# A conditioned S5 block on one core: Lambda's rows turned by one transpose, C's table ahead of the carry, and another order of gelu, states and feed-forward within a turn

## What was changed

Lambda's three vectors land on three partitions of one tile (log_step and Lam_im issued by SyncE, Lam_re by ScalarE's queue, ahead of the condition) and one transpose turns all three, instead of three small matmuls with a wait for log_step alone; VectorE copies them once, and one warming matmul stands there instead of three. The matmul that makes C's table stands in front of the first carry. In every turn gelu of tile 1 comes before the second norm, both states before the scaling of w, and the feed-forward of tile 2 before w's transpose (before, turns 4 and 5 had the first two the other way round, and all turns but the second had the third the other way round). Ahead of the loop VectorE does the second state of chunk 2 and half of chunk 4's statistics before the shift of w of chunk 1.

```diff
-        lam_rows = sb("lam_rows", [1, 3, 4, P])
+        lam_rows = sb("lam_rows", [3, 4, P])
...
 def _(sp):
-            load_lam(log_step, 2, log_step_landed)
-            load_lam(Lam_im, 1, lam_landed)
-            load_lam(Lam_re, 0, lam_landed)
+            for k, source in ((2, log_step), (1, Lam_im)):
+                sp.dma_start(lam_rows[k:k + 1, :, :], lam_row(source)).then_inc(lam_landed, 16)
             load_x(0)
...
 def _(dve):
             dve.wait_ge(lam_in_psum, 1)
-            link(dve.tensor_copy(lam[:, 2:3], p_t1[:, 2:3]))
+            link(dve.tensor_copy(lam[:, :], p_t1[:, 0:3]))
...
-            dve.wait_ge(lam_in_psum, 2)
-            note(dve.tensor_copy(lam[:, 0:2], p_t2[:, 0:2]))
...
             state(2, 0)
             scale_direct_w(1)
+            state(2, 1)
+            raw_stats_of(0, 4, [0, 1])
             shift_direct_w(1)
-            state(2, 1)
...
-            raw1(4)
+            raw_stats_of(0, 4, [2, 3])
...
                     state(i + 2, 0)
-                if i + 1 < NC - 1 and i not in (2, 3):
-                    scale_w(i + 1)
                 if i >= 2 and i + 2 < NC:
                     state(i + 2, 1)
-                if i in (2, 3):
+                if i + 1 < NC - 1:
                     scale_w(i + 1)
...
 def _(act):
+            act.dma_start(lam_rows[0:1, :, :], lam_row(Lam_re)).then_inc(lam_landed, 16)
             act.dma_start(cond_sb[:, :], cond).then_inc(cond_landed, 16)
...
                 gelu(0, i)
-                if i <= 3:
-                    gelu(1, i)
+                gelu(1, i)
                 if i + 1 < NC - 1:
                     norm2(i + 1)
-                if i >= 4:
-                    gelu(1, i)
                 if i + 3 < NC:
                     norm1(i + 3)
                 gelu(2, i)
...
 def _(pe):
-            pe.wait_ge(log_step_landed, 16)
-            pe.matmul(p_t1[:, 2:3], lam_rows[:, 2, :, :].rearrange("o g p -> o (g p)"), ones[0:1, 0:1],
-                      start=True, stop=True).then_inc(lam_in_psum, 1)
-            warm(p_c, 3)
-            pe.wait_ge(lam_landed, 32)
-            for k in range(2):
-                last = pe.matmul(p_t2[:, k:k + 1], lam_rows[:, k, :, :].rearrange("o g p -> o (g p)"),
-                                 ones[0:1, 0:1], start=True, stop=True)
-            last.then_inc(lam_in_psum, 1)
+            pe.wait_ge(lam_landed, 3 * 16)
+            turn(p_t1[:, 0:3], lam_rows[:, :, :].rearrange("k g p -> k (g p)"), 3).then_inc(lam_in_psum, 1)
+            warm(p_c, 1)
...
             state_inputs(0)
-            state_carried(0)
             pe.wait_ge(cT_plain_ready, 1)
             pe.wait_ge(q_table_ready, 1)
             pe.matmul(p_y[0][:, 2 * D:3 * D], q_table[:, :, :].rearrange("k g p -> k (g p)"), cT[:, :],
                       start=True, stop=True).then_inc(cT_in_psum, 1)
+            state_carried(0)
...
                 hidden(2, i)
                 hidden(3, i)
-                if i == 2:
-                    feed_forward(2, i)
-                    turn_w(i + 1)
-                else:
-                    turn_w(i + 1)
-                    feed_forward(2, i)
+                feed_forward(2, i)
+                turn_w(i + 1)
```

More of the change, by code:

```diff
@@ L163, in conditioned_s5_block @@
         x_landed = [sem(f"x_landed{c}") for c in range(NC)]
-        log_step_landed, lam_landed, b_landed, c_landed = (sem("log_step_landed"), sem("lam_landed"), sem("b_landed"),
-                                                           sem("c_landed"))
+        lam_landed, b_landed, c_landed = sem("lam_landed"), sem("b_landed"), sem("c_landed")
         cond_landed, wmod_a_landed, wmod_landed = sem("cond_landed"), sem("wmod_a_landed"), sem("wmod_landed")
@@ L218, in steps, with lam_row @@
             return ap.rearrange("p (s d) -> p s d", s=STEPS)
+        def lam_row(source):
+            return source.rearrange("(o g p) -> o g p", o=1, g=1).broadcast_to([1, 4, P])
         block = ctx.enter_context(nc.Block())
@@ L226, in load_x @@
                   .then_inc(x_landed[c], 16)
-            def load_lam(source, k, landed):
-                sp.dma_start(lam_rows[:, k, :, :], source.rearrange("(o g p) -> o g p", o=1, g=1)
-                             .broadcast_to([1, 4, P])).then_inc(landed, 16)
-            load_lam(log_step, 2, log_step_landed)
-            load_lam(Lam_im, 1, lam_landed)
-            load_lam(Lam_re, 0, lam_landed)
+            for k, source in ((2, log_step), (1, Lam_im)):
+                sp.dma_start(lam_rows[k:k + 1, :, :], lam_row(source)).then_inc(lam_landed, 16)
             load_x(0)
```

## The computation

```python
mod = t @ Wm + bm                                   # six tables of 128 x 128, from the condition t
shift_a, scale_a, gate_a, shift_ff, scale_ff, gate_ff = split(mod, 6)
u = layernorm(y) * (1 + scale_a) + shift_a
Lam_bar = exp((Lam_re + 1j * Lam_im) * exp(log_step))          # 32 complex states
Bu = u @ (((Lam_bar - 1) / Lam)[:, None] * (B_re + 1j * B_im)).T
xs[l] = Lam_bar * xs[l - 1] + Bu[l]                 # the scan over the 32 steps
y = y + gate_a * (2 * (xs @ (C_re + 1j * C_im).T).real + D_diag * u)
scale_c, shift_c = split(t @ Wc + bc, 2)
v = (layernorm(y) * (1 + scale_c) + shift_c) * (1 + scale_ff) + shift_ff
out = y + gate_ff * (gelu(v @ W1 + b1) @ W2 + b2)
```

## The kernel as it stood

| what | value |
|---|---|
| median of 3 runs (lowest, highest) | 106.27 us (104.92, 107.07) |
| the profiled execution's own time | 104.86 us |
| its span | 103.1 us |
| busy share: PE, weight load, VectorE, ScalarE, GpSimd | 95%, 82%, 75%, 53%, 63% |
| chain that ended last: PE, GpSimd, VectorE, ScalarE, DMA | 53%, 20%, 11%, 6%, 3% |
| PE idle in the records, waiting for w's shift on GpSimd | 0.8 us, once |
| granted TensorE clock, mean | 1.0 of full |

### Its profile

How to read it: one execution, slowest core, us unless ns; L and a number is a source line. 1 busy time by engine, 2 the same in 40 slices (tenths; PEclk the granted TensorE clock), 3 DMA queues, 4 the chain that set the end, 5 groups by cost and what they waited for, 6 DMA issues and landing times.

```text
span 103.1 us, 2061 instructions
## 1 busy us (share of the span) xinstructions
PE 97.5 (95%) x667; PEld 84.1 (82%) x667; DVE 77.2 (75%) x301; ACT 54.4 (53%) x121; POOL 65.0 (63%) x118
## 2 busy tenths in 40 slices
PE   5999899999999999979999999998999999999990
PEld 5887488986777989678978897987898989888880
DVE  5299987998997999999495968957695489807072
ACT  0604927992565252873955495459537352373600
POOL 2975497648594998799979887896959604000000
PEclk9999999999999999999999999999999999999999
DMA  1678980000000000200200020011001100020202
GB/s 31 142 230 244 283 327 20 6 3 3 0 0 0 0 6 3 102 0 0 102 0 6 0 102 0 0 42 66 0 0 56 45 0 0 10 102 0 102 25 76
DMA packets 4537, 5.51 MB, mean 53 GB/s; under 512 B 872, under 2 KB 2350, under 8 KB 4527
## 3 DMA queue, kind: packets, MB, share of 16 engines
q1 hardware_dynamic: 4108, 5.18, 15.3%
q10 hardware_dynamic: 290, 0.20, 0.7%
q0 software_dynamic: 128, 0.00, 0.1%
HBM read 3.29 MB, written 2.10 MB: 52 GB/s over the span
## 4 chain that ended last, share of the span: by engine, by line
PE 53%; POOL 20%; DVE 11%; ACT 6%; DMA 3%; issue 3%; SPq 2%; POOLq 0%; DVEq 0%; ACTq 0%
PE p_y L1026 17%; POOL rstd L286 6%; PE p_t L875 5%; PE p_h L991 5%; PE p_h L995 4%; PE p_h L992 4%; DMA x_sb<-in_x_dram 3%; ACT n L784 3%; POOL x_shifted L301 3%; POOL w L354 2%; POOL skip L318 2%; POOL skip_part L309 2%; PE p_bc L926 2%; PE p_bc L911 2%; DVE raw_stats L446 2%
## 5 line engine op out<-in xcount | busy, mean ns | idle before, releaser
L799 ACT ACTIVATE h<-p_h,b_col 128x512 f32<-128x512 f32 x32 | 21.6, 686 | 26.7 <-PE p_h L995 23.5
L1026 PE MATMUL p_y<-w_sb,h 128*128 128x128 f32 x232 | 30.8, 277 | 0.4 <-ACT h L799 0.3
L1026 PEld LDWEIGHTS p_y<-w_sb,h 128*128 128x128 f32 x232 | 28.2, 192 | 1.6 <-ACT h L799 1.3
L286 POOL TENSOR_TENSOR rstd<-var_eps,minus_half 128x4 f32<-128x4 f32 x16 | 16.7, 1045 | 0.2
L774 ACT ACTIVATE n<-x_sb,norm_bias,rstd 128x128 f32<-128x128 f32 x32 | 13.2, 488 | 1.6 <-POOL norm_bias L291 1.6
L991 PE MATMUL p_h<-v_hi,w_lo 128*128 128x512 f32 x28 | 12.3, 440 | 0.0
L992 PE MATMUL p_h<-v_hi,w_hi 128*128 128x512 f32 x28 | 11.0, 394 | 0.0
L995 PE MATMUL p_h<-v_lo,w_hi 128*128 128x512 f32 x28 | 11.0, 394 | 0.0
L784 ACT ACTIVATE n<-y,norm_bias,rstd 128x128 f32<-128x128 f32 x20 | 8.2, 483 | 2.3 <-POOL norm_bias L291 2.3
L280 POOL TENSOR_SCALAR var_eps<-mean_var 128x4 f32<-128x4 f32 x16 | 3.7, 232 | 8.5 <-DVE mean_var L453 7.8
L318 POOL TENSOR_TENSOR skip<-skip_part,x_shifted 128x512 f32<-128x512 f32 x6 | 7.6, 1271 | 2.1 <-DVE w L644 1.3
(11 more groups left out here) (223 smaller groups left out, 201.2 us busy)
## 6 DMA issues: line engine op xcount, KB each, us to landing
x_sb<-in_x_dram SPq DMA_DIRECT2D x8, 256.0 KB, 5.4
out_dram<-y SPq DMA_DIRECT2D x7, 256.0 KB, 2.0
w_sb<-in_L_cond_W_dram SPq DMA_DIRECT2D x2, 256.0 KB, 4.9
wmod<-in_L_cond_Wm_dram SPq DMA_DIRECT2D x1, 256.0 KB, 3.6
out_dram<-y SPq DMA_DIRECT2D x4, 64.0 KB, 1.6
wmod<-in_L_cond_Wm_dram ACTq DMA_DIRECT2D x1, 128.0 KB, 2.3
wmod<-in_L_cond_Wc_dram SPq DMA_DIRECT2D x1, 128.0 KB, 3.9
cond_sb<-in_cond_dram ACTq DMA_DIRECT2D x1, 64.0 KB, 1.9
```

Of the source, the lines that this page charges most:

```text
L286: pool.tensor_tensor(rstd[k][:, c, :], var_eps[k][:, c, :], minus_half[:, :], ALU.pow) \
L799: nc.scalar.activation(h[:, c % 2, f, :], p_h[f % 2][:, :], ACT.Gelu_apprx_tanh, bias=b1_col[:, f:f + 1]).then_inc(h_ready, 1)
L1026: ins = pe.matmul(ff_bank[:, j * D:(j + 1) * D], h[:, c % 2, f, j * NB:(j + 1) * NB], w2_sb[:, f, :], start=False, stop=ends)
```

## Measured

Slower: a run takes 2.8% more time than it did.

The changed kernel takes 108.65 us (108.46 to 108.73, 4 runs); the kernel before took 106.06 us beside it (104.92 to 107.07, 4 runs). The ratio is 1.028, with a 95% interval of 1.019 to 1.036: slower, though the interval leaves open whether by more than 2%. Ratios here leave out the slow executions, those more than 1.5% above the fastest of the same kernel, so they are not quite the quotients of the medians. The profiled execution took 108.46 us, its span is 106.7 us, and the mean granted clock reads 1.0 as before.

The account below looks back on a forecast made before the run. TensorE was taken to bound the kernel from about 12 us on. Terms 1.4 + 0.2 + 0.3 - 0.5 - 0.1 = 1.3 us slower gave near 107.4 us, lowered to 107.0 for merging waits, between 105.0 and 108.6.

Parts of the forecast that it names:

- waits that might merge: Over the whole sum: some of the waits may merge, so 107.0 us was said instead of near 107.4 us.
- feed-forward ahead of w's transpose: Turns 1 and 3 to 6: TensorE is put behind gelu of tile 2; charged 1.4, 0.2 and 0.3 us.
- 0.35 us a turn: Turns 3, 4, 5 and 6: feed-forward first makes TensorE wait for gelu of tile 2; 1.4 us slower together.
- in turn 1 0.3 us were charged: Turn 1: gelu of tile 2 ends later than w comes, so the wait stays and the transpose adds 0.3 us.
- The faster end: Near 105.0 us, if turn 1's norms come forward for gelu of tile 2 and the start returns its saved descriptor.
- v's copy and low part coming late in the last turns: Turns 5 and 6: only one feed-forward tile stands between w's transpose and the next hidden layer; 0.2 us slower.
- the start, counted as nothing: Start: x's first chunk issued one descriptor sooner, but its statistics stand behind Lambda's arithmetic, now needing three loads; nothing counted.
- Gelu of tile 1 ahead of the norm: Turn 4: frees TensorE's wait, 0.29 us idle and about 0.27 us hidden; 0.5 us gained, nothing in turn 5.
- C's table ahead of the carry: The matmul making C's table, placed before the first carry, fills a gap; 0.1 us gained.

## Afterwards

### Why the prediction was wrong

The forecast was 107.0 us in a range of 105.0 to 108.6, likeliest within 2%. Measured were 108.65 us, just above the range, and a ratio of 1.028 (1.019 to 1.036). The direction of the sum was right, and its size was not: 1.3 us were summed up, and the medians are 2.6 us apart. By the traces 2.05 us of these arose in the turns, where the terms came to 1.4; that leaves some 0.5 us for the part ahead of them, where 0.1 was to be gained. Two smaller slips lowered the number: 106.27 + 1.3 is 107.6 and not 107.4, and a further 0.4 us were taken off for waits that might merge, which did not merge.

**The main cause: feed-forward ahead of w's transpose, 2.7 us, where 1.9 were charged.** With that order alone put back, the changed kernel took 105.97 us instead of 108.65, and its turns 63.90 us instead of 66.51. The prediction had the mechanism: TensorE waits for gelu of tile 2, which ends after the last hidden tile is issued, while w's transpose had filled that time. Two of its terms held: 0.35 us a turn were charged, and turns 3, 4 and 5 lost 0.36, 0.33 and 0.38 us, and turn 6 0.37 besides what follows below; in turn 1 0.3 us were charged and 0.45 measured, since gelu of tile 2 stands there behind two norms on ScalarE, so that TensorE waits 1.30 us for it, longer than the 0.76 us that it had waited for w. The faster end that the prediction held possible, with turn 1's norms drawn forward by VectorE's earlier states and statistics, did not come: the gelus of tiles 2 and 3 began 7.81 us into turn 1, against 7.77 before.

**The term that was mis-sized: v's copy and low part coming late in the last turns, charged with 0.2 us.** With the transpose later, only one tile of feed-forward is left between it and the next hidden layer in turns 5 and 6, where no transpose of n is left to stand there too. The transpose, v's copy on ScalarE (0.59 us) and its low part on VectorE (0.70 us) follow each other, and the third matmul of turns 6 and 7 waits for that low part. With the order put back, turn 6 goes from 7.93 to 7.21 us and turn 7 from 7.79 to 7.41. The wait itself is read between the starts of the first and the second hidden tile: 1.13 instead of 0.78 us in turn 6 and 1.14 instead of 0.78 in turn 7, together 0.71 us instead of 0.2. It shows as 0.45 instead of 0.23 us ahead of turn 6's third matmul and 0.34 instead of 0.23 behind it.

**The step that failed: the start, counted as nothing.** The prediction looked at x's statistics, which stand behind Lambda's arithmetic, saw that Lambda now needs all three loads, and put down no price for it. It did not ask what the load placed first on ScalarE's queue delays. That issue took 1.46 us (the condition's own had taken 0.39), so the condition was issued at 2.29 instead of 0.79 us and landed 3.1 us after that instead of 1.9. TensorE turns the condition before Lambda, in program order, and sat idle for 1.93 us; VectorE took Lambda up at 6.22 instead of 4.38 us. TensorE's first matmul with Lambda's table, from which every trace takes 23.7 to 23.8 us to turn 1, began at 14.20 instead of 12.64 us, and so turn 1 began 1.5 us later. Both VectorE's table (1.56 us later) and TensorE itself came late to that matmul: TensorE's matmuls ahead of it were longer at half pace (1.49 us for two of 384 columns that had taken 0.81), and by an estimate from the other late traces it would have been there at about 14.1 us even with the table ready. With the old order of feed-forward and w's transpose and this start, VectorE had Lambda at 5.19 us already, and turn 1 began at 38.39, later still, as TensorE waited 0.90 and 0.97 us for two loads behind the first on that queue and then worked at half pace. How much of the half pace comes from the idle 1.93 us is not isolated: one of the two traces of the unchanged kernel shows it for longer too, without the idle time. With Lam_re moved back to SyncE's queue, and the one transpose and the one warming matmul kept, VectorE had Lambda at 4.52 us, turn 1 began at 36.24 us, and the kernel took 106.81 us, 1.84 less than with the change. So neither the transpose nor its wait for three loads held up turn 1; the place of one small load did.

Where the 1.46 us of issue come from is not isolated by a run. SyncE issued log_step from 0.80 to 1.54 us, in the same time, and ScalarE's issue ended 0.72 us after that; in another execution with the same start it took 1.28 us. The Trainium skill, "Perfetto Trace Analysis", section "DMA Instruction — HWDGE (DVE, Sync)", has the descriptor generator locked for exclusive use by a DMA, with the wait for the lock inside the time that the profiler reports; the trace does not bear such a wait out, as SyncE's next issue, of Lam_im, took 0.59 us from 1.60 us, as in the kernel before, while ScalarE's was still reported as running.

**What held.** Gelu of tile 1 ahead of the norm was put at 0.5 us gained, all in turn 4. With both costly parts put back, turn 4 takes 9.66 us instead of 10.20, and the traced span is 102.5 us against 103.1. TensorE's wait for that gelu is gone there, though no run parts this move from the states ahead of w's scaling. C's table ahead of the carry was put at 0.1 us; turn 1 of that kernel begins at 36.28 instead of 36.38 us, which is less than executions of one kernel differ by.

**Why the traces are 3.6 us apart and the medians 2.6.** The start of the kernel before varies by itself. Its first trace is at full TensorE pace by 6.4 us; a second trace of the unchanged kernel (105.61 us) reached that only near 9.8 us and began turn 1 0.67 us later, with turns as long as before. Its 19 executions beside the experiments ran from 104.83 to 107.18 us, with a median of 106.17. So the sum has one more term: the typical execution before already carried about 1 us of this, which the first trace did not show, and the prediction, which set out from the median and read its terms from that trace, could not see it. That all of the spread comes from there is argued from these traces and not shown for each run.

### What to carry to other kernels

A load moved to another queue is paid for by whatever stood first there: look at what the first instruction of each engine waits for, and put a small load with many consumers behind it, or keep it where it was. When work fills a wait of an engine, moving it behind that wait costs the wait, and may cost more: ask what in turn waits for the moved work, here v's copy and low part two engines on, and whether any other work is left between them in the last turns. Before the terms are summed from one trace, compare its own time with the median: here the traced execution was 1.2 us below the middle.

### What the runs showed of the hardware that was not expected

TensorE's half pace at the start ends at very different times for the same first instructions: pairs of 128x128 matmuls follow each other after 0.43 us, then after 0.22 us, a step by two as between TensorE's levels of 1.2 and 2.4 GHz, while the granted clock reads 1.00 over the whole stretch. With the old start the step came by 6.4 us in the first trace of the kernel before, near 9.8 us in the second, near 10.7 us with Lambda's part put back, and by about 6 us with both parts put back. TensorE had been busy without a gap of note since 1.1 us in all four. After the change, with 1.93 us idle ahead of the condition's transpose, the half pace lasted beyond 11.1 us (the two matmuls of 384 columns at 9.69 took 1.49 us, against 0.81 at full pace) and was over by 12.6 (two of 256 columns took 0.60 us there, as in the kernel before). The Trainium skill, "TensorE: Matmul & The Clock Gate", section "What's actually happening", tells that the number of slow matmuls at the start differs from run to run of one kernel; the two traces of the unchanged kernel, at full pace by 6.4 and near 9.8 us, agree.

The start with one transpose, all loads of Lambda on SyncE's queue and one warming matmul instead of three gave 106.68 to 107.10 us in ten executions, where the old start in the same order of turns gave 106.82 to 108.05 in four. That it is steadier is not shown: with the old order of feed-forward and w's transpose, the old start gave 104.11 to 104.27 us in four. Its modulation begins at 5.00 us instead of 6.4, so that it can run at half pace until 8.2 us and TensorE still stands ready when the first norm ends.
